# Cross-attention with a routed layer: VectorE's query moments ahead of the affine terms, with a new order at the beginning, at the seam and in the routed scaling

**Profiler page.** The page is one execution under the profiler, slowest core; times in us unless marked ns, Lnnn a source line. Parts: engine busy times, 40 slices in busy tenths (PEclk is TensorE's granted clock), DMA queues, the critical chain, the costliest instruction groups (busy, mean ns, idle before and its releaser), DMA issues.

```text
span 1647.2 us, 38402 instructions
## 1 busy us (share of the span) xinstructions
PE 1598.1 (97%) x10831; PEld 882.3 (54%) x10831; DVE 1341.1 (81%) x5433; ACT 1215.2 (74%) x3467; POOL 1138.3 (69%) x3048
## 2 busy tenths in 40 slices
PE   4998899999999999999999999999999999999999
PEld 2544445555555555555555555555555555544444
DVE  7888888898898888988888889888889888754444
ACT  5788777787888888888888888888888888522222
POOL 5778757887787777777877777778778777522121
PEclk9999999999999999999999999999999999999999
DMA  5878743333333333333433333333333333033333
GB/s 172 174 151 154 145 94 78 74 84 78 81 82 80 82 81 78 87 78 81 86 80 81 79 82 84 81 81 85 81 78 88 78 82 71 19 99 99 97 96 96
DMA packets 344866, 150.56 MB, mean 91 GB/s; under 512 B 308322, under 2 KB 309245, under 8 KB 344656
## 3 DMA queue, kind: packets, MB, share of 16 engines
q1 hardware_dynamic: 340908, 141.30, 39.1%
q10 hardware_dynamic: 3748, 6.82, 1.1%
HBM read 67.16 MB, written 6.55 MB: 45 GB/s over the span
## 4 chain that ended last, share of the span: by engine, by line
PE 79%; DVE 9%; POOL 4%; issue 4%; ACT 2%; DMA 1%; SPq 0%; POOLq 0%; DVEq 0%; ACTq 0%
PE bank L234 20%; PE bank L235 20%; PE bank L236 20%; PE bank L939 5%; PE bank L941 5%; DVE hb L248 2%; PE bank L955 2%; PE bank L988 1%; PE bank L997 1%; PE bank L989 1%; DVE scratch L1653 1%; DVE scratch L1588 1%; DVE scratch L1599 1%; DVE bst L1544 1%; DVE scratch L1578 1%
## 5 line engine op out<-in xcount | busy, mean ns | idle before, releaser
L234 PE MATMUL bank<-wh,scratch 128*128 128x512 f16 (+1 forms) x1656 | 630.2, 381 | 19.8 <-DVE scratch L1599 11.5
L235 PE MATMUL bank<-wl,scratch 128*128 128x512 f16 (+1 forms) x1656 | 629.9, 380 | 0.0
L236 PE MATMUL bank<-wh,scratch 128*128 128x512 f16 (+1 forms) x1656 | 629.6, 380 | 0.0
L1294 ACT ACTIVATE scratch<-bank,rc 128x128 f16<-128x128 f32 (+2 forms) x1456 | 395.1, 382 | 66.8 <-DVE rc L1643 44.2
L1653 DVE SCALAR_TENSOR_TENSOR scratch<-bank,rc,scratch 128x128 f16<-128x128 f32 (+2 forms) x1456 | 389.5, 341 | 41.5 <-ACT scratch L1294 41.5
L248 DVE BATCH_NORM_STATS2 hb<-bank 128x6 f32<-128x128 f32 (+1 forms) x1656 | 346.0, 277 | 14.5 <-PE bank L236 12.0
L236 PEld LDWEIGHTS bank<-wh,scratch 128*128 128x128 f16 (+1 forms) x1656 | 165.4, 100 | 194.0 <-issue 2.6
L234 PEld LDWEIGHTS bank<-wh,scratch 128*128 128x128 f16 (+1 forms) x1656 | 165.2, 100 | 183.0 <-issue 19.7
L235 PEld LDWEIGHTS bank<-wl,scratch 128*128 128x128 f16 (+1 forms) x1656 | 165.4, 100 | 152.5 <-issue 2.6
L688 POOL TENSOR_TENSOR scratch<-xh,scratch 128x512 f16<-128x512 f32 (+1 forms) x182 | 210.1, 1155 | 19.8 <-ACT scratch L1270 19.7
L939 PE MATMUL bank<-scratch 128*128 128x132 f16 (+3 forms) x1616 | 204.5, 220 | 2.8 <-POOL scratch L710 2.6
(11 more groups left out here) (275 smaller groups left out, 2692.9 us busy)
## 6 DMA issues: line engine op xcount, KB each, us to landing
scratch<-in_ctx_dram SPq DMA_DIRECT2D x181, 256.0 KB, 2.9
scratch<-in_x_dram SPq DMA_DIRECT2D x50, 256.0 KB, 3.0
scratch<-scratch SPq DMA_TRANSPOSE x462, 2.4
out_dram<-scratch ACTq DMA_DIRECT2D x25, 256.0 KB, 2.3
qu<-in_L_xattn_w_in_dram SPq DMA_DIRECT2D x4, 512.0 KB, 7.6
qu<-in_L_xattn_w_out_dram SPq DMA_DIRECT2D x1, 2048.0 KB, 11.2
qu<-in_L_ffn_W_dram SPq DMA_DIRECT2D x1, 1024.0 KB
qu<-scratch SPq DMA_TRANSPOSE x50, 3.3
```

The lines of the kernel that those rows point to most:

```text
L234: nc.tensor.matmul(bank[0:n, :], hi, w_hi, start=start, stop=False, skip_group_check=True)
L235: nc.tensor.matmul(bank[0:n, :], hi, w_lo, start=False, stop=False, skip_group_check=True)
L236: return nc.tensor.matmul(bank[0:n, :], lo, w_hi, start=False, stop=stop, skip_group_check=True)
L1294: last = nc.scalar.activation(kh[0:n, k, h, 2:RC], bank[0:n, n_h * D:n_h * D + D], ACT.Copy, scale=rc[0:n, k, h:h + 1])
```

**Starting point.**

| what | value |
|---|---|
| time, median of 3 runs (lowest to highest) | 1649.46 us (1647.98 to 1652.5) |
| the profiled execution's own time | 1648.89 us |
| its span | 1647.2 us |
| TensorE busy | 1598.1 us (97%) |
| VectorE busy | 1341.1 us (81%) |
| ScalarE busy | 1215.2 us (74%) |
| GpSimd busy | 1138.3 us (69%) |

**Computes.**

```python
# x: (32, 100, 512), ctx: (32, 722, 512); H = 8 heads, D = 128, DIM = 512
def attn(q, k):                                   # k is also v
    proj = lambda t: (layer_norm(t, ln_g, ln_b) @ w_in.T)  # -> heads (8, batch, rows, 128)
    f_q, f_k = proj(q), proj(k)
    cosine_sim = f_q @ f_k^T / (norm(f_q) * norm(f_k))
    q_ratio = 2 * min(var(f_q), 1) / (var(f_q) + 1)        # k_ratio alike
    feat_corr = sum over rows of centred f_q^T f_q         # off-diagonal part, per head
    cov = cosine_sim * exp(-5 * norm(feat_corr) / D**2)
    w = softmax(small network of mean(f_q), mean(f_k))     # 3 weights per head
    mixed = w0 * cosine_sim + w1 * cov + w2 * q_ratio * k_ratio^T
    return concat_heads(mixed @ f_k) @ w_out.T + b_out
x = x + attn(layernorm(x), ctx)
idx = argmax(log_softmax(logits) + gumbel(u))
x = x + layernorm(x) @ W[idx] + b[idx]                     # the routed layer
```

**Change tried.** VectorE: in the query steps `query_moments(i + 3)` comes before `query_affine(i + 2)`; at the beginning the bounds of gain and bias come first, the moments of tile 0 after the bounds, and the affine terms of tile 0 after the top is found; `route_index` moves into step 1; the largest elements of the routed matrix come one step later. GpSimd: takes the five alpha scalars from VectorE and the scaling of the routed matrix from ScalarE. ScalarE: the `less_last` and `weights_high` calls are reordered. TensorE: two heads are turned before the bound is, and the first projection goes chunk by chunk, its first half before the last weight chunks are turned. SyncE: the last query tiles are turned before the hats at the seam, and the routed loads come at steps 3 and 5.

```diff
@@ sync: query_step, key_step @@
-                    if i == 2:
+                    if i == 3:
                         routed.append(load_routed())
-                    if i == 3:
+                    if i == 5:
                         load_routed_bias(routed[0])
...
                     if T == CB - 2:
+                        query_turn(QT - 2, 1 - LASTQ)
                         query_hat_turn(QT - 5)
-                        query_turn(QT - 2, 1 - LASTQ)
+                        query_turn(QT - 1, LASTQ)
                         query_hat_turn(QT - 4)
-                        query_turn(QT - 1, LASTQ)
+                        key_turn(0)
                         query_hat_turn(QT - 3)
-                        key_turn(0)
+                        key_turn(1)
                         query_hat_turn(QT - 2)
-                        key_turn(1)
-                        query_hat_turn(QT - 1)
                         sp.wait_ge(q_fc, QT)
...
                     if T >= CB - 2:
                         key_turn(T - 2)
+                    if T == CB - 2:
+                        query_hat_turn(QT - 1)
@@ gpsimd @@
+                def routed_scaled(c):
+                    pool.wait_ge(f_scaled, 1)
+                    nc.gpsimd.tensor_tensor(f_raw[:, c, :], f_raw[:, c, :], col(FSC).to_broadcast([P, DIM]), ALU.mult).then_inc(f_sc, 1)
...
-                    if h == H - 3:
-                        query_low(0, 0)
-                        query_sum_rows(0, 0)
+                query_low(0, 0)
+                pool.wait_ge(w_power, 4)
+                alpha = chain(pool, w_alpha)
+                alpha(pool.tensor_scalar(col(INV_A), col(WP), 1.0 / XS, None, ALU.mult))
...
+                query_sum_rows(0, 0)
                 query_low(1, 1)
                 pool.wait_ge(w_bias, H)
                 query_sum_rows(1, 1)
                 def query_step(i, k):
+                    if 14 <= i < 14 + CH:
+                        routed_low(i - 14)
...
-                    if 3 <= i < 3 + CH:
-                        routed_minus_last((i - 3,))
-                    if 13 <= i < 13 + CH:
-                        routed_low((i - 13,))
+                    if 4 <= i < 4 + CH:
+                        routed_minus_last((i - 4,))
+                    if 12 <= i < 12 + CH:
+                        routed_scaled(i - 12)
@@ tensor @@
+                def first_query_proj(half):
+                    pe.wait_ge(q_th[0], query_turned(0))
+                    at = slice(half * HW, half * HW + HW)
+                    for c in range(CH):
+                        pe.wait_ge(wt_lo, half * CH + c + 1)
+                        last = split_product(Q_PR[half], P, xTh[:, 0, c, :], xTl[:, 0, c, :], wh[:, c, at], wl[:, c, at], c == 0, c == CH - 1)
+                    last.then_inc(q_proj, 1)
...
+                turn_weights(0, range(CH - 1), (0, 1))
                 turn_tops(w_bound, MAX, col(WMAXP), TOPS)
-                turn_weights(0, range(CH - 1))
+                turn_weights(0, range(CH - 1), (2,))
                 spread_top(w_bound, TOP_THERE, cf[0:1, WTOP:WTOP + 1], TOP)
+                turn_weights(0, range(CH - 1), (3,))
                 turn_weights(0, (CH - 1,))
                 turn_weights(1, range(CH - 1))
+                first_query_proj(0)
                 pe.wait_ge(w_power, 1)
                 turn_weights(1, (CH - 1,))
-                query_proj(0, 0, 0)
-                query_proj(0, 0, 1)
+                first_query_proj(1)
@@ scalar: routed_high only splits now; the beginning @@
-                    for c in parts:
-                        nc.scalar.activation(f_raw[:, c, :], f_raw[:, c, :], ACT.Copy, scale=col(FSC)).then_inc(f_sc, 1)
...
-                    if 12 <= i < 12 + CH:
-                        routed_high((i - 12,))
+                    if 13 <= i < 13 + CH:
+                        routed_high(i - 13)
@@ vector: beginning @@
+                query_moments(0, 0)
                 dve.wait_ge(w_bound, TURNED_TOPS)
...
-                fold_bias(0)
+                query_affine(0, 0)
                 dve.wait_ge(w_bound, TOP_SPREAD)
                 power_of_two(v, chain(dve, w_power), col(WMAX), col(WP), col(WS), 1.0, TOP)
-                for h in range(1, HH):
+                for h in range(HH):
                     fold_bias(h)
-                query_moments(1, 1)
                 for n in range(CH):
                     weights_low(n)
-                    if n == 1:
-                        query_affine(1, 1)
-                query_moments(2, 0)
+                    if n == CH - 2:
+                        query_moments(1, 1)
+                query_affine(1, 1)
                 for h in range(HH, H):
                     fold_bias(h)
-                query_affine(2, 0)
                 for n in range(CH, 2 * CH):
                     weights_low(n)
...
+                query_moments(2, 0)
@@ vector: query_step @@
                     if has(i - 1):
                         query_sum_squares(i - 1, 1 - k)
+                    if i == 0:
+                        query_stats(0, 0, 0)
                     if i > 0:
-                        either(query_affine, key_affine, i + 2, k)
+                        either(query_moments, key_moments, i + 3, 1 - k)
+                    either(query_affine, key_affine, i + 2, k)
+                    if i == 0:
+                        query_stats(0, 0, 1)
+                        query_moments(3, 1)
                     if has(i - 1):
                         query_invert_norm(i - 1, 1 - k)
-                    if has(i - 1):
                         query_hats(i - 1, 1 - k)
-                    either(query_moments, key_moments, i + 3, 1 - k)
```

More of the change, by code:

```diff
@@ L758, in routed_minus_last, with routed_low @@
                         nc.gpsimd.tensor_tensor(f_raw[:, c, :], f_raw[:, c, :], f_last if c < CH - 1 else f_last3, ALU.subtract).then_inc(f_sub, 1)
-                def routed_low(parts):
-                    for c in parts:
-                        pool.wait_ge(f_hi, c + 1)
-                        nc.gpsimd.tensor_tensor(fl[:, c, :], f_raw[:, c, :], fh[:, c, :], ALU.subtract).then_inc(f_lo, 1)
+                def routed_scaled(c):
+                    pool.wait_ge(f_scaled, 1)
+                    nc.gpsimd.tensor_tensor(f_raw[:, c, :], f_raw[:, c, :], col(FSC).to_broadcast([P, DIM]), ALU.mult).then_inc(f_sc, 1)
+                def routed_low(c):
+                    pool.wait_ge(f_hi, c + 1)
+                    nc.gpsimd.tensor_tensor(fl[:, c, :], f_raw[:, c, :], fh[:, c, :], ALU.subtract).then_inc(f_lo, 1)
                 pool.memset(ident[:, :], 0.0).then_inc(ident_ready, 1)
@@ L782, in _ @@
                     pool.tensor_tensor(w_g[:, h, :], w_raw[:, h, :], g_bc, ALU.mult).then_inc(w_gain, 1)
-                    if h == H - 3:
-                        query_low(0, 0)
-                        query_sum_rows(0, 0)
+                query_low(0, 0)
+                pool.wait_ge(w_power, 4)
+                alpha = chain(pool, w_alpha)
+                alpha(pool.tensor_scalar(col(INV_A), col(WP), 1.0 / XS, None, ALU.mult))
+                alpha(pool.tensor_tensor(col(INV_A2), col(INV_A), col(INV_A), ALU.mult))
+                alpha(pool.tensor_scalar(col(C_NUM), col(INV_A2), 1.0 / (D - 1), None, ALU.mult))
+                alpha(pool.tensor_scalar(col(C_DENK), col(C_NUM), 0.5, None, ALU.mult))
+                alpha(pool.tensor_scalar(col(C_DENQ), col(C_NUM), 0.5 / QR_SCALE, None, ALU.mult))
+                query_sum_rows(0, 0)
                 query_low(1, 1)
@@ L877, in query_proj @@
                     wait(pe, q_qcl, 2 * i + half - 3)
-                    if i == 0:
-                        pe.wait_ge(wt_lo, 4 * half + 4)
                     project(Q_PR[(2 * k + half) % 4], xTh[:, k], xTl[:, k], P, half).then_inc(q_proj, 1)
+                def first_query_proj(half):
[5 more added lines that the diff above has]
+                    last.then_inc(q_proj, 1)
                 def query_correlate(i, k):
@@ L1006, in out_turn_ratios, with turn_weights @@
                     last.then_inc(z_t, 1)
-                def turn_weights(half, chunks):
-                    for k in range(HH):
+                def turn_weights(half, chunks, heads=range(HH)):
+                    for k in heads:
                         if CH - 1 in chunks:
@@ L1371, in out_weights, with routed_high @@
                     nc.scalar.activation(woT[:, h, :], banks[0][:, :], ACT.Copy).then_inc(ot_act, 1)
-                def routed_high(parts):
-                    act.wait_ge(f_scaled, 1)
-                    for c in parts:
-                        nc.scalar.activation(f_raw[:, c, :], f_raw[:, c, :], ACT.Copy, scale=col(FSC)).then_inc(f_sc, 1)
-                    for c in parts:
-                        act.wait_ge(f_sc, c + 1)
-                        nc.scalar.activation(fh[:, c, :], f_raw[:, c, :], ACT.Copy).then_inc(f_hi, 1)
+                def routed_high(c):
```

(62 more changed lines are left out.)

**Forecast.** The prediction took VectorE to pace the query stage's 25 row tiles, about 7.0 us each. Gains of 8 (moments), 2.5 (beginning) and 3 (seam), less 1 (scaling on GpSimd), made 12.5 us, so 1637 us, range 1630 to 1644.

**Effect.** Run time stayed within half a per cent, down by 0.39%.

| | before | after |
|---|---|---|
| time, median of 6 runs | 1650.59 us | 1643.65 us |
| lowest to highest | 1647.98 to 1652.5 | 1643.0 to 1645.74 |
| ratio to before, 95% interval | | 0.9961 [0.9951, 0.9971] |
| span of the profiled execution | 1647.2 us | 1642.0 us |

The change saves about 7 us of 1650. The profile page of the changed kernel: span, TensorE's busy time, and the chain that ended last, by engine.

The account below looks back on a forecast made before the run.

Parts of the forecast that it names:

- the term of 8 us for the moments: Query tiles: moments of tile i+3 fill VectorE's wait for ScalarE's deviation; 21 tiles of 0.44 us, less 1 us, is 8 us.
- the price of the scaling pass: Routed scaling moved from ScalarE to GpSimd, about 1.3 us a pass: two tiles with two extra passes may cost 1 us.
- The beginning brings 2.5 us.: Beginning: first query projection goes ahead of the last turned weight chunks, first-half statistics no longer wait; gain 2.5 us.
- The seam brings 3 us of the 4.72.: Seam: TensorE's 4.72 us wait for a turned tile queued behind a transposition of hats; issued first, worth 3 us.
- The strongest way to the other side: Query tiles: late norms move the gap, loaded GpSimd delays low parts 0.4 us in 21 tiles; 1658 us; slower had 0.04.

**Why the prediction was wrong in the size of the gain.**

It gave 1637 us with a range of 1630 to 1644, and a gain of 12.5 us. The kernel took 1643.65 us, so the direction held, and the time lies just inside the upper edge. But the gain was half of what was forecast: 5.8 us from the 1649.46 us that the forecast started from, 6.9 us from the 1650.59 us of all runs beside it. The failed step is the term of 8 us for the moments, together with the price of the scaling pass. The forecast let the affine terms come 0.5 us later at no cost, because ScalarE and TensorE had time to spare, and left out what that does to GpSimd, whose variance terms VectorE needs next. The runs showed 3.0 to 3.9 us over the query stage for the moments, and 1.8 to 2.7 us of loss for the scaling instead of 1.

**The main cause of the measured time.** Most of the gain comes from the two ends of the query stage, and little from the moments and the scaling, to which the forecast gave 7 us together: they brought 1.2 to 1.5 us. With the beginning and the seam alone changed, the kernel took 1644.62 us, 0.30% less than before, and VectorE's norm of the last query tile came at 208.42 us instead of 213.84. With the moments ahead and the scaling on GpSimd added, the kernel took 1643.65 us, 0.39% less, and the query stage from first norm to last is shorter by 1.2 us (171.47 instead of 172.71). VectorE no longer waits 0.48 us per tile for ScalarE, but in 15 of the tiles from 40 us on it waits for GpSimd's variance terms, 12.5 us in all. That GpSimd's work sets this wait is shown by taking some of it away: with 504 of its 512 columns of row sums left out, about 1.1 us per tile, the 22 query tiles ahead of the seam took 149.11 us instead of 157.89, and the kernel 1635.63 us.

**"VectorE paces the tiles, and filling its wait of 0.44 us per tile brings 8 us."** The wait was read rightly and did go. But the next engine was close behind. The forecast looked at ScalarE's and TensorE's spare time, and at GpSimd's only in the tiles with the scaling. GpSimd's wait for VectorE was 1.30 us in a plain tile (one without extra passes) of the kernel before:

```profile
171.41 0.20 POOL L680 TENSOR_TENSOR qr<-rsm 128x8 f32<-128x8 f32 x1 [1.30 <-DVE rsm L1603]
```

Yet that was not spare time once the order changed. The variance terms begin behind three GpSimd passes of about 1.2 us, VectorE's next reciprocal needs them, and the first of these passes needs the high part that ScalarE writes after normalising. With the moments first, the normalising comes later, and GpSimd stands idle 0.46 or 0.90 us for that high part in a plain tile, where it had no such wait before. So in plain tiles it is not the load of GpSimd alone that holds VectorE, but a path through ScalarE and GpSimd. How much of VectorE's wait is due to the late high part and how much to GpSimd's passes, no run separates. The plain tiles fell from 6.95 us to 6.38 and 6.82 in turn, 0.33 us each, and the tiles with extra work gave less. With the moments put behind again and all else of the change kept, the query stage took 3.9 us longer and the kernel, by the ratios, 4.6 us. With the scaling on ScalarE the same exchange gave 3.0 us and 3.1 us. So the term of 8 us was two to three times too large. With GpSimd lightened by the row sums the moments ahead were worth 5.9 us over the query stage, and 0.57 us in each plain tile. Even then VectorE waited 4.9 us for GpSimd, over 7 tiles.

**"The scaling on GpSimd costs 1 us."** It cost 1.7 to 3.1 us. That is by the ratios; over the query stage it is 1.8 to 2.7 us. The forecast counted two tiles, as if slack stood behind them. But four tiles took 7.8 to 8.0 us where they had taken 7.0, one of them with the scaling alone (1.04 us) and three with the low part (1.16 us) as well, and in those three GpSimd had no gap but 0.32 us. The pass lengthened these tiles by most of its 1.04 us: by 0.8 us each with the moments ahead, and by about 1.0 us in three of the four with the moments behind. ScalarE had done the scaling in 0.71 us, in time that it had to spare. With the scaling alone put back on it, the four tiles took 28.65 us instead of 31.78, and the kernel 1641.22 us.

The Trainium skill, GPSIMD Engine Reference, section "Engine selection", holds GpSimd to be about twice as slow as VectorE for elementwise work on two inputs. The trace agrees about so: 1.27 us for the float32 row sum of 128x512 on GpSimd, 0.69 us for VectorE's multiplication of 128x512 results of the projection by their reciprocal norms, which has two inputs too: 1.8 times.

**"The beginning brings 2.5 us."** The head start was larger, 4.5 us at the first norm in the changed kernel and 5.3 us in the kernel with the beginning and the seam alone. But it was partly given back at once: the next tile took 8.3 us instead of 6.94, since GpSimd had not caught up with its own opening work: VectorE waited 1.02 us for it there. With the light GpSimd and the moments behind it took 6.94 us. In the kernel with the beginning and the seam alone the first twelve tiles took 88.35 us against 85.78 before, so 2.7 us of the 5.3 were left at tile 12, close to the 2.5. The sum is near, but by two errors against each other: the forecast left the weight work as it was, and the last turned chunk begins 2.6 us earlier; and it had no term for what GpSimd then takes back.

**"The seam brings 3 us of the 4.72."** The size held: TensorE's wait fell from 4.72 to 1.62 us, and the last two query tiles became 2.67 us shorter with the beginning and the seam alone, 3.64 us with the moments ahead as well. But two things that the forecast did not name went into it, and nearly cancel. Behind its 4.72 us of idling TensorE, whose granted clock had been 1.00 from 190 to 192 us, had one of 0.50 from 196 to 198 us, its lower level of 1.2 GHz, and of 0.65 from 198 to 200 us. Eight matmuls began 0.41 us apart on average where later ones began 0.22 apart, which makes 1.6 us. In the changed kernel the clock is 1.00 from 190 to 196 us, behind a wait of 1.62 us. Against that, TensorE's next wait, for VectorE's low part, grew from 1.15 us to 3.01 with the beginning and the seam alone (2.06 in the whole change).

**The strongest way to the other side** had the right place (the gap moves to VectorE's next wait, and GpSimd's load delays it) and the wrong size. It took the whole gap to be lost in each tile and the head start with it, at 1658 us. In 15 of the tiles GpSimd did hold VectorE, but for 0.35 us in every second plain tile and 1.50 us in a routed one, and the head start was kept in part.

Only the tile times of single profiled executions stand behind the split into first tiles, routed tiles and plain tiles. The 0.8 us between the first norms of kernels with the same opening (35.71 to 36.55 us) shows how far such a number can be trusted. From the norm of the last query tile to the end of the span, where all these kernels do the same work, the profiled executions took between 1433.2 and 1438.1 us. So a difference of the whole times by 3 to 6 us need not be the query stage's alone, and the tile times are the better measure of its parts.

**What to carry to other kernels.**

A wait that is filled shortens a loop only down to the next engine's own loop. So before pricing it, add up the work of each engine over one period, small instructions included, and follow who needs its last result and what its first pass waits for: GpSimd's 1.3 us wait per tile looked like slack, and was used up by a faster VectorE, a high part that came later from ScalarE and, in four tiles, one more pass. Don't move a pass to the engine that comes next in pace, even if it looks idle for a third of the span (GpSimd was busy 69% of it); put it on one that keeps a long wait (here ScalarE, 26.6 us for VectorE's statistics from 40 to 230 us after the change). And try each part of a bundle alone: this one held a part that cost 1.7 to 3.1 us, and it would have been 1641.2 us without it.

**What the runs showed of the hardware.**

The multiplication of 128x512 float32 by one value per partition took 1.04 us on GpSimd and 0.71 us on ScalarE; adding two full tiles took GpSimd 1.27 us. The seven variance instructions on 128x8 elements ran from 139.76 to 141.70 us: 1.94 us, more than one and a half passes over 128x512, with linked instructions about 0.3 us apart.

Behind 4.72 us of idling TensorE ran at half of its clock (granted 0.50 from 196 to 198 us), and behind 1.62 us of it at full clock (1.00 from 190 to 196 us).
